# Cross-attention with a fused layer norm on one core: another order of the work ahead of the loop

## The diff under test

Nothing that is computed is changed in kind; what is moved or added:

- The weights of K and Q are loaded in three parts of 128, 128 and 256 columns; the last parts are issued later, and GpSimd scales the last part of Wq. Masks 1 to 3 and Wv are issued later as well.
- Each stack is loaded with its two copies of the high part ahead of the low part, and waits for the low part's store only before the latter.
- The first maxima are stored and read back through ScalarE's queue instead of SyncE's. The -1 rows of k_stack are set at the start and not after the low weights of V.
- The second sequence's x is loaded ahead of the writes of the split weights, and cast and split in units 1 and 2 instead of -1, 0 and 1.
- The first half of V's first tile waits for the high weights alone, with its four products with the low weights last.
- In unit 4, VectorE adds one half of the last probabilities of group 0. The dummy matmuls at the start are 18 instead of 9.

```diff
-DUMMIES = 9
+DUMMIES = 18
...
+    SECOND_CASTS = {1: ((1, 0), (1, 1)), 2: ((1, 2), (1, 3))}
+    SECOND_SPLITS = {1: ((1, 0), (1, 1)), 2: ((1, 2), (1, 3))}
     CASTS = {15: ((1, 0), (1, 1)), 0: ((1, 2), (1, 3)), 3: ((0, 0), (0, 1)),
              4: ((0, 2), (0, 3))}
...
+        if -1 <= y <= 2:
+            first = self.SECOND_CASTS if when is self.CASTS else self.SECOND_SPLITS
+            return [(1, use, t) for use, t in first.get(y, ())]
...
-            load_weight(WqT, probs[:, 1], wq_loaded, others)
-            load_weight(WkT, probs[:, 0], wk_loaded, others)
+            load_weight(WqT, probs[:, 1], wq_cols[1], cols[1])
+            load_weight(WkT, probs[:, 0], wk_cols[1], cols[1])
...
-                sp.wait_ge(lo_kept[i % 2], FULL * (i // 2 + 1))
...
-                for part, src in enumerate((0, 1, 0) if kind == "Q" else (0, 0, 1)):
+                for part, src in (((0, 0), (1, 0), (2, 1)) if kind == "Q" else
+                                  ((1, 0), (2, 0), (0, 1))):
+                    if src:
+                        sp.wait_ge(lo_kept[i % 2], FULL * (i // 2 + 1))
...
             def store_maxes(g):
+                if g == 0:
+                    return
...
             def load_maxes(g):
+                if g == 0:
+                    return
...
+                    if tile == ("K", 0, 0):
+                        load_weight(WkT, probs[:, 0], wk_cols[2], cols[2])
                     if tile == ("Q", 0, 0):
                         stack("K", 0)
                         stack("Q", 0)
-                        load_input(0, 2, (1, 2, 3))
+                    if tile == ("Q", 0, 1):
+                        load_weight(WqT, probs[:, 1], wq_cols[2], cols[2])
+                        load_input(0, 2, (1,))
+                    if tile == ("K", 0, 1):
+                        load_input(0, 2, (2, 3))
                         load_weight(WvT, probs[:, 2], wv_loaded)
-                    if tile == ("K", 0, 1):
                         stack("Q", 1)
                         stack("K", 1)
...
                 if y == -2:
+                    load_input(1, 1)
                     scratch(1, (ctx_hi[:, :, :].bitcast(FP32), ctx_lo[:, :, :].bitcast(FP32)),
                             wq_scratch)
...
-                if at == 13 and 0 < seq < NB - 1 or y == -2:
+                if at == 13 and 0 < seq < NB - 1:
                     load_input(seq + 1, 1)
...
+            pool.wait_ge(consts_made, 7)
+            nc.gpsimd.memset(k_stack[3 * D:3 * D + 2, :, :].bitcast(FP32),
+                             -1.0).then_inc(minus_ones, 1)
+            pool.wait_ge(minus_ones, 1)
...
+                if y == -6:
+                    pool.wait_ge(wq_cols[2], FULL)
+                    nc.gpsimd.tensor_scalar(probs[:, 1, :, 2 * P:H], probs[:, 1, :, 2 * P:H], SCALE,
+                                            None, ALU.mult).then_inc(wq_scaled, 1)
+                    pool.wait_ge(wq_scaled, 3)
...
                         add_half(g, 0)
-                        add_half(g, 1)
+                        if g:
+                            add_half(g, 1)
...
                     low_weights(probs[:, 2], wv_hi[:, :, :], wv_lo[:, :, :], wv_split)
-                    pool.wait_ge(wv_split, 2)
-                    nc.gpsimd.memset(k_stack[3 * D:3 * D + 2, :, :].bitcast(FP32),
-                                     -1.0).then_inc(minus_ones, 1)
-                    pool.wait_ge(minus_ones, 1)
...
+            def first_rows_of_maxes():
+                act.wait_ge(max_turned, 1)
+                nc.scalar.dma_start(max_scratch[0].rearrange("b a h c i -> (b a h c) i"),
+                                    max_turns[:, :]).then_inc(max_stored, FULL)
+                act.wait_ge(max_stored, FULL)
+                for part in range(2):
+                    row = q_stack[3 * D + part:3 * D + part + 1, 0:HG, :]
+                    nc.scalar.dma_start(
+                        row.bitcast(FP32).rearrange("p h (c b i) -> p (h c) b i", c=NC, b=HG),
+                        max_scratch[0, :, part:part + 1].rearrange("b a h c i -> a (h c) b i")
+                    ).then_inc(max_loaded[0], FULL)
...
             for y in range(START, END):
+                if y == -2:
+                    first_rows_of_maxes()
...
+                if y == 4:
+                    add_heads(dve, nc.vector, 0, 3, 1)
...
                     elif kind == "V" and seq == 0:
-                        pe.wait_ge(wv_split, 2)
+                        pe.wait_ge(wv_split, 2 if n else 1)
...
+                elif tile == ("V", 0, 0):
+                    pe.wait_ge(wv_split, 2)
...
-                if kind in "QK":
+                if kind in "QK" or tile == ("V", 0, 0):
                     last = 2 if n == 0 else 1
```

More of the change, by code:

```diff
@@ L250, in sem @@
             return ctx.enter_context(nc.semaphore(name))
-        wv_loaded, wk_loaded, wq_loaded, wo_loaded = (
-            sem("wv_loaded"), sem("wk_loaded"), sem("wq_loaded"), sem("wo_loaded"))
-        wk_first, wq_first = sem("wk_first"), sem("wq_first")
+        wv_loaded, wo_loaded = sem("wv_loaded"), sem("wo_loaded")
+        wk_cols = [sem(f"wk_cols{n}") for n in range(3)]
+        wq_cols = [sem(f"wq_cols{n}") for n in range(3)]
         col_bias_loaded, bo_loaded = sem("col_bias_loaded"), sem("bo_loaded")
@@ L409, in store_row @@
                              ).then_inc(rows_stored[n % NC], FULL)
-            first, others = slice(0, P), slice(P, H)
-            load_weight(WkT, probs[:, 0], wk_first, first)
+            cols = (slice(0, P), slice(P, 2 * P), slice(2 * P, H))
+            load_weight(WkT, probs[:, 0], wk_cols[0], cols[0])
             load_input(0, 0)
-            load_weight(WqT, probs[:, 1], wq_first, first)
+            load_weight(WqT, probs[:, 1], wq_cols[0], cols[0])
             load_input(0, 1)
@@ L637, in _ @@
             for y in range(START, END):
+                if y == -7:
+                    pool.wait_ge(wk_cols[2], FULL)
+                if y == -6:
[3 more added lines that the diff above has]
+                    pool.wait_ge(wq_scaled, 3)
                 if y in PLAN.MAKE:
@@ L841, in _ @@
             nc.vector.memset(q_stack[:, 0].bitcast(FP32), 1.0).then_inc(filled, 1)
-            dve.wait_ge(wk_first, FULL)
+            dve.wait_ge(wk_cols[0], FULL)
             make_weights(dve, nc.vector, ("K", 0, 0))
@@ L845, in _ @@
                 split_first(0, t)
-            dve.wait_ge(wq_first, FULL)
+            dve.wait_ge(wq_cols[0], FULL)
             nc.vector.tensor_scalar(probs[:, 1, :, 0:P], probs[:, 1, :, 0:P], SCALE, None,
@@ L858, in prologue @@
                 if y == -9:
-                    dve.wait_ge(wq_loaded, FULL)
-                    nc.vector.tensor_scalar(probs[:, 1, :, P:H], probs[:, 1, :, P:H], SCALE, None,
+                    dve.wait_ge(wq_cols[1], FULL)
+                    nc.vector.tensor_scalar(probs[:, 1, :, P:2 * P], probs[:, 1, :, P:2 * P], SCALE, None,
                                             ALU.mult).then_inc(wq_scaled, 1)
@@ L864, in prologue @@
                 if y == -8:
-                    dve.wait_ge(wk_loaded, FULL)
+                    dve.wait_ge(wk_cols[1], FULL)
                     make_weights(dve, nc.vector, ("K", 0, 1))
```

## The computation

```python
Q = split_heads(x @ Wq.T + bq);  K = split_heads(ctx @ Wk.T + bk);  V = split_heads(ctx @ Wv.T + bv)
scores = einsum('bhqd,bhkd->bhqk', Q, K) / sqrt(32)
scores = where(mask == 0, -1e9, scores)
attn = softmax(scores, axis=-1)
out = merge_heads(einsum('bhqk,bhkd->bhqd', attn, V)) @ Wo.T + bo
y = out + x
return (y - mean(y)) / sqrt(var(y) + 1e-5) * ln_g + ln_b
```

## The kernel as it stood

| | before |
|---|---|
| time, median of 3 runs | 1649.05 us (1645.4 to 1649.42) |
| profiled execution | 1650.03 us, span 1648.2 us |
| TensorE busy (PE) | 1606.8 us, 97% of the span |
| VectorE, ScalarE, GpSimd busy | 71%, 81%, 84% |
| TensorE busy in 0 to 10, 10 to 20, ... 90 to 100 us | 4.77, 9.66, 7.59, 10.00, 8.63, 8.59, 4.05, 8.88, 9.18, 6.95 us |
| granted clock of TensorE in the same stretches | 0.89, 0.77, 0.91, 0.74, 0.94, 0.89, 0.79, 0.70, 1.00, 0.66 |
| busy share of the DMA engines in the same stretches | 0.76, 0.77, 1.03, 1.00, 0.96, 0.66, 1.01, 0.51, 0.64, 1.05 |
| TensorE busy, 100 to 240 us | 139.4 of 140 us |
| first exponential (ScalarE, line 737) starts | 68.43 us |

### Profiler output for the unedited kernel

How to read it: one execution, slowest core, us unless ns; L and a number is a source line. 1 busy time by engine, 2 the same in 40 slices (tenths; PEclk the granted TensorE clock), 3 DMA queues, 4 the chain that set the end, 5 groups by cost and what they waited for, 6 DMA issues and landing times.

```text
span 1648.2 us, 25804 instructions
## 1 busy us (share of the span) xinstructions
PE 1606.8 (97%) x7989; PEld 1031.2 (63%) x7989; DVE 1173.1 (71%) x2870; ACT 1342.2 (81%) x1550; POOL 1388.5 (84%) x865
## 2 busy tenths in 40 slices
PE   8799999999999999999999999999999999999988
PEld 6546666666666666666666666666666666666643
DVE  5557777767767677776767777776776767777776
ACT  4478898887988888888887988888798888989773
POOL 2477899898998989899898988989899898989875
PEclk8899999999999999999999999999999999999988
DMA  8777686775866767686775857677586776768412
GB/s 275 249 204 221 161 241 184 218 212 164 249 187 213 212 177 229 168 253 179 211 225 167 256 157 235 192 210 220 161 242 190 218 218 169 236 168 242 120 46 71
DMA packets 198537, 327.60 MB, mean 199 GB/s; under 512 B 39296, under 2 KB 41344, under 8 KB 198400
## 3 DMA queue, kind: packets, MB, share of 16 engines
q1 hardware_dynamic: 198400, 325.94, 68.8%
HBM read 236.72 MB, written 89.13 MB: 198 GB/s over the span
## 4 chain that ended last, share of the span: by engine, by line
PE 83%; DMA 6%; ACT 3%; DVE 3%; issue 2%; POOL 2%; SPq 0%; POOLq 0%; ACTq 0%; DVEq 0%
PE proj_bank L1283 40%; PE ctx_bank L1182 13%; PE exp_banks L1166 13%; PE ring L1150 13%; DMA stack_scratch<-qk_hi 5%; PE ring L1203 3%; ACT probs L737 1%; PE ring L1212 1%; ACT qk_hi L762 1%; DVE ring L887 1%; DVE qk_lo L931 1%; POOL total L575 1%; DMA x_raw<-xT_dram 0%; DMA q_stack<-stack_scratch 0%; ACT rows L768 0%
## 5 line engine op out<-in xcount | busy, mean ns | idle before, releaser
L887 DVE CUSTOM_DVE_ANT_0 ring<-ring,bias 128x512 f32<-128x512 f32 x1024 | 690.0, 710 | 320.1 <-PE ring L1150 319.2
L737 ACT ACTIVATE probs<-exp_banks 128x1024 f32<-128x1024 f32 x512 | 524.1, 1024 | 206.3 <-PE exp_banks L1166 203.6
L711 ACT CAST exp_banks<-biasT 128x1024 f32<-128x1024 bf16 x507 | 515.6, 1017 | 23.2 <-ACT probs L737 0.4
L1150 PE MATMUL ring<-k_stack,q_stack 96*128 96x512 f32 x1024 | 332.8, 402 | 5.1 <-DMA q_stack<-stack_scratch 2.4
L1166 PE MATMUL exp_banks<-q_stack,k_stack 98*128 98x512 f32 x1024 | 328.0, 402 | 4.0 <-DVE exp_banks L978 2.3
L583 POOL TENSOR_TENSOR total<-total,probs 128x1024 f32<-128x1024 f32 x124 | 294.6, 2399 | 9.4 <-POOL total L575 0.4
L575 POOL TENSOR_TENSOR total<-total,probs 128x2048 f32<-128x2048 f32 x62 | 285.9, 4611 | 8.9
L575 POOL TENSOR_TENSOR total<-probs 128x2048 f32<-128x2048 f32 x62 | 285.5, 4605 | 0.1
L1182 PE MATMUL ctx_bank<-probs,v 128*32 128x512 f32 x2048 | 274.8, 609 | 3.1 <-DVE recipT L959 3.1
L1150 PEld LDWEIGHTS ring<-k_stack,q_stack 96*128 96x128 f32 x1024 | 195.2, 191 | 64.2 <-DVE maxes L887 14.9
L1166 PEld LDWEIGHTS exp_banks<-q_stack,k_stack 98*128 98x128 f32 x1024 | 193.4, 190 | 58.4 <-issue 8.0
(11 more groups left out here) (168 smaller groups left out, 2323.4 us busy)
## 6 DMA issues: line engine op xcount, KB each, us to landing
w_tile<-w_scratch SPq DMA_DIRECT2D x240, 256.0 KB, 3.5
k_stack<-stack_scratch SPq DMA_DIRECT2D x192, 256.0 KB, 4.7
q_stack<-stack_scratch SPq DMA_DIRECT2D x192, 256.0 KB, 6.7
stack_scratch<-qk_lo SPq DMA_DIRECT2D x128, 256.0 KB, 2.9
stack_scratch<-qk_hi SPq DMA_DIRECT2D x124, 256.0 KB, 2.6
c_raw<-cT_dram SPq DMA_DIRECT2D x64, 256.0 KB, 3.4
x_raw<-xT_dram SPq DMA_DIRECT2D x64, 256.0 KB, 4.8
rows<-x_dram SPq DMA_DIRECT2D x64, 256.0 KB, 5.0
```

The costliest lines, as they stand in the source:

```text
L711: nc.scalar.copy(exp_banks[:, 2 - 2 * wave:4 - 2 * wave, :], biasT[:, kc:kc + 1, :].to_broadcast([P, 2, L])).then_inc(seeded, 1)
L737: nc.scalar.activation(probs[:, u % PS, 2 - 2 * wave:4 - 2 * wave, :], exp_banks[:, 2 - 2 * wave:4 - 2 * wave, :], ACT.Exp).then_inc(exps, 1)
L887: nc.vector.tensor_tensor_reduce(out=ring[:, n % 2], in0=ring[:, n % 2], in1=bias[:, c], scale=1.0, scalar=LOWEST, op0=ALU.subtract, op1=A ...
L1150: nc.tensor.matmul(ring[:, n % 2], q_stack[0:3 * D, at, c * P:(c + 1) * P], k_stack[0:3 * D, at, :], start=True, stop=True).then_inc(ring_ ...
```

## Measured

The edit hardly moved the run time (+0.26%).

| | before | after |
|---|---|---|
| time, median (19 runs of each) | 1648.07 us (1643.92 to 1652.41) | 1651.4 us (1647.97 to 1654.44) |
| ratio to before | | 1.0026, 95% interval 1.0017 to 1.0036 |
| span of the profiled execution | 1648.2 us | 1650.1 us |
| first shifted scores start (TensorE) | 60.41 us | 64.41 us |
| first exponential starts (ScalarE) | 68.43 us | 65.50 us |

The kernel got slower by about 4 us (0.26% of 1648 us; the two medians differ by 3.3 us, and the text goes by the ratio) where 12 us less was forecast. The exponential did move forward, but it gained nothing: the first shifted scores came 4.0 us later than before, and GpSimd began the sums 4.3 us later.

What follows compares the result with a forecast made beforehand. TensorE bounds the loop (97% busy), so only an earlier full pace pays. The terms sum to 11 to 14 us; with some returning as stack waits, 12 us off 1649.05 gives 1637 us, range 1629 to 1644.

Steps and rivals of the forecast that it cites:

- The x cast: Ahead of unit 0's exponentials and V's copy: casting x in units 1 and 2 frees ScalarE from x's load; 6 us.
- The first stacks: Before the loop: column loads, high parts not waiting for low ones and longer warm-up cut the wait for stacks; 2 to 4 us.
- The maxima and the memset: Before the first shifted scores: k_stack's memset (5.23 us) and the maxima's store (5.50 us) leave the chain; about 2 to 3 us.
- The sums: At TensorE's last wait, 3.0 us for GpSimd's sums: VectorE takes half of the 4.67 us; 1 us counted.
- The transfers as the limit: Up to 50 us: transfer engines nearly full, no byte saved, so more gain is limited and some returns as waits for stacks.
- The other side: Held ScalarE delays V's copies and seeds, GpSimd's splits delay sums another 5 us, no x cast gain: 1655 us; slower 0.04.

## Review

### Why the prediction was wrong

**The main cause.** The casts and splits of the second sequence's x were moved into units 1 and 2, right in front of group 0's sums on GpSimd. The whole change with only these put into their old units took 0.9982 of the time before (95% interval 0.9967 to 0.9996); with them in units 1 and 2 it took 1.0026 (1.0017 to 1.0036). In the traces GpSimd's first addition moved by this from 84.31 to 75.84 us and the matmuls of group 0's sums from 97.14 to 89.55 us. In the kernel after, the delay by the splits used up what the x cast gained, and the 4.0 us by which the first shifted scores came later, from the late weight columns and the queue of the maxima, were left as the loss, less the 1.3 us by which the additions got shorter.

**The x cast, predicted to give 6 us.** Casting the second sequence's x in units 1 and 2 was to keep its late load from holding ScalarE ahead of unit 0's exponentials. The mechanism was right, and so was its size: between the first shifted scores and the first exponential ScalarE lost 8.0 us before and 1.1 us after. But the step to the end of the chain failed. The exponential does not set the pace there; GpSimd's additions do, 12 to 14 us in a row for a group, and the split of the next group's maxima goes ahead of them in its stream. The prediction saw the splits in units 1 and 2 right ahead of the sums and still counted 1 us in favour. They cost: the way from the first exponential to GpSimd's first addition grew from 11.6 to 18.8 us. That eats the 6.9 us which the exponential had gained. What frees ScalarE without this price is the earlier load of x, which was in the change too: with x early and the casts in their old units, scores to sums took 25.4 us, against 33.8 us before.

**The first stacks, predicted to give 2 to 4 us.** Less weight data ahead of them, their high parts first and a longer warm-up were to bring the first loads of the stacks, and with them the first scores, forward. They gave nothing: the first scores started at 29.17 us (28.70 before). With the longer warm-up the clock was granted at 1.00 in each of the first three stretches of 10 us (0.89, 0.77 and 0.91 before), but TensorE only came to its wait for the stacks earlier, at 25.5 instead of 26.3 us, and waited 3.7 instead of 2.4 us. The columns held back left the DMA engines less busy between 10 and 20 us (a share of 0.68 after 0.77, 222 after 279 GB/s), and the last columns of Wk then went out right ahead of the stacks. High parts first brought nothing either: with the old order the first scores started at 28.99 us. What the prediction left out was the price, that Wq's last columns now queued behind the stacks and were scaled by GpSimd, for 2.77 us. Q's third projection began at 36.42 us instead of 33.56 us, and TensorE's granted clock in 30 to 40 us was 0.52 instead of 0.74: it was full up to 30 us, behind the wait of 3.7 us, and at the lower of its two levels (0.50, or 1.2 GHz of 2.4) from 31 us on, over the next wait of 3.3 us as well. With these columns loaded at the start the first shifted scores came 1.8 us earlier and the time was 1.0008 of before (0.9992 to 1.0024), some 3 us less than after the change, though the two intervals overlap.

**The maxima and the memset, predicted to give 2 to 3 us.** The memset of k_stack, put at the start, and the store of the first maxima, put into ScalarE's queue, were both to leave the chain. The memset did. The store stayed on it, at 6.22 us instead of 5.50 us (6.5 us with the maxima back in SyncE's queue), and the load took 4.9 us instead of 2.0 us, as SyncE, no longer waiting for the maxima, put x and the writes of the split weights beside it (no run parts the queue from this traffic). TensorE now waited 2.2 us for this load, where it had reached the shifted scores without a wait. With the maxima back in SyncE's queue the first shifted scores came 1.7 us earlier and the time was 1.0001 of before (0.9990 to 1.0012). The Trainium skill says in "DMA: Bandwidth & Descriptors", section "Issuing engines are not separate DMA queues", that transfers started by different engines end up on the same 16 DMA engines and interleave, so that a second issuer saves issue time only. This case's traces agree: 4.9 us for 8 KB beside the other queue's traffic, 2.0 us without it.

**The sums, predicted to give 1 us.** VectorE's half did shorten GpSimd's last addition, from 4.67 to 3.41 us, and TensorE's wait of 3.0 us for it is gone; but the additions began 4.3 us later, and TensorE had stood still for 3.2 us and 3.0 us on the way there, for row maxima and for the seeds of the exponential banks. With x's casts in their old units the sums no longer hung on GpSimd, done at 87.65 us, but on VectorE, whose half took 3.37 us and held up the row maxima behind it until the sums began at 89.55 us. No run leaves this half out.

**The transfers as the limit.** The prediction took the DMA engines, nearly full up to 50 us, as the limit on more. They were so from 20 to 50 us (busy shares of 1.03, 1.00 and 0.96 before), not in the first 20 us (0.76 and 0.77). That part of the gain returns as waits for stacks was right, though it was not what decided. With casts, maxima and columns all put back the kernel took 0.9955 of the time before (0.9938 to 0.9972), about 7.4 us less. Between the forecast (12 us less) and the result (4.3 us more) lie some 16 us; these three parts make up 11.7 us of them. In the kernel with all three put back TensorE stood still for 3.43 us ahead of the scores of group 3, until the last load of their stack of Q had landed (at 95.68 us, scores at 95.77 us). That this wait makes up most of what is left is argued and not shown.

**The other side.** The way to a slower kernel that the prediction named, ScalarE held by the maxima and the sums delayed by the splits, is what happened, at 1651 us rather than 1655 us. It was given a chance of 4 in 100 because the terms were added up one by one, each at the place where it acts, and not followed down the stream of the engine that has the next deadline.

What stays open: of the ratio's 4 us, group 1's sums show 1.1 us in these two traces. The rest lies within the loop and the tail, where two traced executions with the same loop code differ by up to 5.6 us (groups 1 to 60 took 3.9 us more than before in the kernel after, and 1.7 us less with x's casts put back); only the many runs settle the sign.

### What to carry to other kernels

Moving work out of a wait is worth what the next engine in the chain makes of it: look at where the moved work lands in that engine's program order, and fill its idle time rather than the units in which its own chain runs. A small transfer got no fast lane here by a queue of its own (8 KB took 4.9 us), and an issuer's wait that seems to cost time may be what keeps bulk traffic away from it. Deferring a load helps only if the transfers that it made room for were really behind it, and if its own user can still wait.

### What was not expected of the hardware

The memset of two partitions by 6144 elements took 5.22 us on GpSimd in either place. Put at the start, it holds a cast of VectorE. VectorE's and GpSimd's lines of the kernel after (timeline, columns as above):

```profile
2.32 5.22 POOL L568 MEMSET k_stack<- 2x6144 f32 x1
...
3.60 4.22 DVE L334 CAST wo_hi<-probs 128x512 fp32r<-128x512 f32 x1 [2.22 <-DMA probs<-WkT_dram]
```

The same cast took 0.43 us before; here it ends at 7.82 us, just behind the memset's end at 7.54 us. The Trainium skill states in "SBUF — State Buffer", section "Who interferes with whom", that a cast of VectorE in a two-port mode and a GpSimd instruction exclude each other for a whole instruction; the two lines agree with it, though they do not show the cast's mode. Here it cost little, since TensorE's dummies run until 8.22 us and K's first projection started at 8.60 us (8.93 before), with 1.0 us of wait for the low parts of the context behind it.
